# The attention maximum as two rows of a stacked operand, with the score groups first in each half round

## The chip, the core and the metric

The kernel runs on one core of one Trainium2 chip. The core has five engines with queues of their own: TensorE (PE in the rows), VectorE (DVE), ScalarE (ACT), GpSimd (POOL) and SyncE (SP). Each works through its instructions in order; between engines there are only semaphores. A DMA is issued by an engine's queue and moves its data beside the engines. The metric is the device time in microseconds of one execution.

## What is computed

The reference is one decoder layer with three parts, each followed by a layer norm: a state-space mixer, an attention in which the queries come from `x` and the keys and values from a context, and a mixture of eight experts of which each token uses two. The change lies in the attention alone.

```python
# x, ctx: (32, 128, 128); 16 heads of 8 channels
xq, xk, xv = proj(x, wq), proj(ctx, wk), proj(ctx, wv)
scores = einsum('bhqd,bhkd->bhqk', xq, xk) / sqrt(HD)
scores = where(causal, scores, -inf)
probs = softmax(scores)
out = einsum('bhqk,bhkd->bhqd', probs, xv).transpose(0, 2, 1, 3).reshape(b, s, DM)
out = einsum('bsd,ed->bse', out, wo)
x = layernorm(x + out)
```

## The kernel before

Three phases follow one another. The mixer works on pairs of sequences, 16 pairs in all. Then comes the attention with its layer norm and the routing of the tokens, again pair by pair. Then the experts work through 72 tiles of 128 tokens, and at the end the two parts of each token are added, normalised and written out.

**The attention.** A round is one pair `n`, a half round is one sequence `j` (0 or 1) of the pair. `rounds_of_pairs` calls `half(n, p, turn, j, has)` for each engine; `p` is `n % 2`, and `has(k)` says whether pair `n + k` exists. Each engine's order is written out by hand in its own `half`, and it is the order of its queue. A half round works on several sequences at once:

- the *score groups* `S_(0)` to `S_(3)` (`scores`, L823 and L826) for the next sequence: for four heads at a time, a causal mask and then queries against keys, into a bank of 128 queries x 4 x 128 keys. VectorE takes the maximum over the keys (`reduce_max`, L1400), from two banks in turn;
- the *transposed groups* `T_(0)` to `T_(3)` (`scores_T`, L844 to L849) for the current sequence: the same scores with keys on the partitions, less the maximum of each query, from which ScalarE takes the exponentials (`exps`, L1147) into `pT`;
- `values` (L860, L864) for the sequence before: the exponentials against the values and against ones, which gives the sums of the softmax. ScalarE inverts the sums (`invert`, L1154 and L1156), VectorE multiplies (`normalise`, L1423), TensorE projects (`out_proj`, L875), VectorE adds the result to `x` (`residual`, L1428).

Precision is kept by parts: queries and keys are cut into bf16 parts by `split_qk` on VectorE, written to a scratch in DRAM and read back as `stack[p][0]` (queries) and `stack[p][1]` (keys), 72 rows on the partitions with all products of parts that count (`spread` and `restack` on SyncE). The maximum is negated and cut into two bf16 parts by `split_max`, turned by TensorE (`turn_max`, L834) and copied out by VectorE (`copy_nmT`, L1417) to `nm_T`, 128 x 128. In a transposed group each head then has two matmuls: keys against queries with 72 rows (L848), and `sel_max`, which picks the two parts of this head out of `nm_T`, with 128 rows (L849).

**Around it.** In the first half of a round the rows of the pair two rounds back are transposed for the router (`turn_x2`, L884, which waits for ScalarE's `copy_row`, L1162 and L1163), ScalarE copies the result (L1173) and `logits` (L890) multiplies it. Also in the first half, the queries, keys and values of the pair two rounds ahead are begun: four transposes (`front_tr`, L696) and the products (`front_qk`, L705); `front_v` (L712) follows in the second half, with `split_qk` (L1359 to L1363). ScalarE copies the rows for the router at the end of each second half.

The queue of TensorE in a half round is, before the change:

```python
S_(0); turn_x2 (j = 0); T_(0); S_(1); counts (j = 1); logits (j = 0)
T_(1); front_v (j = 1); S_(2); values; S_(3); front_tr (j = 0)
T_(2); T_(3); front_qk (j = 0); out_proj; turn_max
```

Of the kernel before, what the change touches and what calls it, by code (L numbers as in the profile page):

```python
# [35 lines left out]
POOLN = 5 * 2 + 2 + 4 + 4 + 4 + 3 + 4 + 2  # L36
# [8 lines left out]
def build(nc, t, out):  # L45
# [15 lines left out]
    with ExitStack() as ctx:  # L61
# [118 lines left out]
        sel_max = sb("sel_max", [P, HEADS, P], BF16)  # L180
# [9 lines left out]
        nm_rest = [sb(f"nm_rest{j}", [P, HEADS]) for j in range(2)]  # L190
        nm_T = [sb(f"nm_T{j}", [P, P], BF16) for j in range(2)]
# [14 lines left out]
        stack = [[sb(f"stack{p}{s_}", [KROWS, 2, HEADS, S], BF16) for s_ in range(2)] for p in range(2)]  # L206
# [58 lines left out]
        s_aprep = sem("act_prep")  # L265
# [23 lines left out]
        nm_s, nmT_ps, nmT_r = sem("nm_split"), sem("nmT_ps"), sem("nmT_r")  # L289
# [5 lines left out]
        c3, rw_ld, rw_t = sem("consts3"), sem("rw_loaded"), sem("rw_turned")  # L295
# [96 lines left out]
        def _(sp):  # L392
# [32 lines left out]
            def spread(n, p, k):  # L425


                sp.wait_ge(q_st, 3 * n + 3)
                w = scr[p]
                sp.dma_start(w[0, 0:2 * NPART, :, :].rearrange("i r s -> r i s"),  # L430
                             qk_part[p][:, 0, :, :, :].rearrange("r j i s -> r (j i) s")).then_inc(scr_w[p], 16)
                for j in range(2):
                    for slot, parts_ in ((0, NPART), (NPART, 2)):
                        sp.dma_start(w[1, 5 * j + slot:5 * j + slot + parts_, :, :].rearrange("i r s -> r i s"),
                                     qk_part[p][:, 1, j, 0:parts_, :]).then_inc(scr_w[p], 16)
                sp.wait_ge(scr_w[p], k * 80 + 80)

            def restack(n, p, j):
# [3 lines left out]
                for s_ in range(NPART):  # L442
                    for a, first in ((0, NPART * j), (1, 5 * j + s_)):
                        sp.dma_start(stack[p][a][24 * s_:24 * s_ + 24, j, :, :],
                                     scr[p][a, first:first + NPART, :, :].rearrange("i (d h) s -> (i d) h s", h=HEADS)).then_inc(st_ld[p][j], 16)

# [64 lines left out]
        def _(pool):  # L511
# [31 lines left out]
            const(sel_max[:, :, :], [(ALU.not_equal, -HEADS * i, [[-1, HEADS], [0, P]], 1, 1.0) for i in range(NMAX)], 0.0)  # L543
# [116 lines left out]
        def _(pe):  # L660
# [21 lines left out]
            pe.transpose(bank[5][:, 0:NE], rw_nat[:, :], ident[0:NE, 0:NE]).then_inc(rw_t, 1)  # L682
# [133 lines left out]
            def scores(n, p, j, g, k):  # L816
# [7 lines left out]
                for q in range(HG):  # L824
                    h = HG * g + q
                    last = pe.matmul(b[:, q * P:(q + 1) * P], stack[p][0][:, j, h, :], stack[p][1][:, j, h, :],  # L826
# [3 lines left out]
            def turn_max(n, j):  # L830
                m = n * 2 + j
                pe.wait_ge(nm_s, m * 3 + 3)
# [4 lines left out]
            def scores_T(n, p, j, g):  # L837

                m = n * 2 + j
                if g == 0:  # L840
                    pe.wait_ge(nmT_r, m + 1)
# [3 lines left out]
                for q in range(HG):  # L845
                    h = HG * g + q
                    o = b[:, q * P:(q + 1) * P]
                    pe.matmul(o, stack[p][1][:, j, h, :], stack[p][0][:, j, h, :], start=False, stop=False)  # L848
                    last = pe.matmul(o, sel_max[:, h, :], nm_T[j][:, :], start=False, stop=(q == HG - 1))  # L849
                last.then_inc(t_ps, 1)  # L850

            def values(n, p, j):
# [3 lines left out]
                pe.wait_ge(v_r, n + 1)  # L856
                wait(pe, an_r, m)
# [45 lines left out]
            def half(n, p, turn, j, has):  # L903
# [19 lines left out]
                T_(0)  # L923
                S_(1)
                if j == 1 and has(-2):
                    counts(n - 2, p)
                if j == 0 and has(-2):
                    logits(n - 2, p)
                T_(1)
                if j == 1 and has(1) and has(-1):  # L930
                    front_v(n + 1, 1 - p)
                S_(2)
                if bef:
                    values(bn, (1 - p) if j == 0 else p, bj)
# [81 lines left out]
        def _(act):  # L1016
# [6 lines left out]
            nc.scalar.activation(a_neg[:, :], a_log[:, :], ACT.Exp).then_inc(s_aprep, 1)  # L1023
# [68 lines left out]
            act.wait_ge(rw_t, 1)  # L1092
# [64 lines left out]

            def copy_row(n, p, turn):
# [7 lines left out]
            def half(n, p, turn, j, has):  # L1166
                bn, bj = (n - 1, 1) if j == 0 else (n, 0)
                cur, bef = has(0), has(0 if j else -1)
                if j == 1 and has(2) and has(0):
# [4 lines left out]
                if cur:  # L1174
                    exps(n, j, 0)
                    exps(n, j, 1)
# [6 lines left out]
                if cur:  # L1183
                    exps(n, j, 2)
                    exps(n, j, 3)
# [50 lines left out]
        def _(dve):  # L1236
# [50 lines left out]
            dve.wait_ge(s_aprep, 1)  # L1287
# [115 lines left out]
            def split_max(n, j):  # L1403
# [4 lines left out]
                dve.wait_ge(nm_s, m * 3 + 1)  # L1408
# [67 lines left out]
            def half(n, p, turn, j, has):  # L1476
# [160 lines left out]
```

## Time and profile before

| | |
|---|---|
| median of 3 runs | 765.55 us (765.15 to 767.73) |
| the profiled execution | 767.41 us |
| its span, first to last instruction | 765.6 us |
| TensorE's mean granted clock | 0.960 of full speed |
| PE busy | 666.7 us, 87% of the span |
| PE weight loads busy | 579.1 us, 76% |
| DVE busy | 469.3 us, 61% |
| ACT busy | 368.6 us, 48% |
| POOL busy | 289.7 us, 38% |

Weight loads of TensorE run beside its matmuls and have a row of their own, PEld. Matmuls are pipelined, so a matmul's duration is longer than its distance to the next one. SPq and ACTq are DMA issues on those queues. In the attention phase, from about 199 to 480 us, the pairs follow one another in rounds of one length.

### The profile page before, as it was taken

What the parts mean: (1) busy time and instruction counts of PE and PEld (TensorE: products, weight loads), DVE (VectorE), ACT (ScalarE), POOL (GpSimd) and SP (SyncE); (2) the same over time, 40 slices, a digit from 0 to 9 for tenths busy, and PEclk for the clock granted to TensorE, in tenths of its full rate; (3) what the DMA queues carried; (4) which work ended last, traced back from release to release, by engine and by line L of the source; (5) the groups of instructions that cost most, each with busy time, mean ns of one, the idle gap of its engine ahead of it and who ended that gap; (6) DMA issues with size and microseconds to landing.
All of it is one profiled execution on the core that took longest, in us unless ns stands there. A gap on an engine that the chain in (4) does not pass through costs nothing.

```text
span 765.6 us, 22082 instructions
## 1 busy us (share of the span) xinstructions
PE 666.7 (87%) x7006; PEld 579.1 (76%) x7070; DVE 469.3 (61%) x1697; ACT 368.6 (48%) x925; POOL 289.7 (38%) x456
## 2 busy tenths in 40 slices
PE   5999999999599999999999998769999999999930
PEld 5998888888477777777777777648888888888820
DVE  3656666666656777777777786564454544444435
ACT  2454444445144544544455445365555554555516
POOL 8455565554200322222332232422333433433433
PEclk9999999999799999999999999689999999999975
DMA  7899996000675445445555440361111111111145
GB/s 199 132 187 181 179 179 120 0 0 14 160 197 130 118 121 136 126 126 132 134 140 132 112 105 16 108 200 40 41 45 45 41 43 47 41 41 48 31 144 203
DMA packets 116617, 80.30 MB, mean 105 GB/s; under 512 B 42072, under 2 KB 105440, under 8 KB 116576
## 3 DMA queue, kind: packets, MB, share of 16 engines
q1 hardware_dynamic: 111072, 68.68, 41.1%
q0 software_dynamic: 4352, 8.99, 4.0%
q10 hardware_dynamic: 1152, 2.10, 0.7%
q8 instruction: 25, 0.41, 0.2%
q14 instruction: 16, 0.13, 0.1%
HBM read 40.06 MB, written 37.57 MB: 101 GB/s over the span
## 4 chain that ended last, share of the span: by engine, by line
PE 67%; DVE 13%; issue 8%; ACT 5%; DMA 3%; SPq 1%; DVEq 1%; ACTq 0%; POOL 0%; POOLq 0%
PE bank L994 13%; PE bank L1010 8%; PE bank L1001 5%; PE bank L848 3%; PE bank L741 3%; PE bank L722 3%; PE bank L849 3%; PE bank L826 3%; PE bank L860 3%; PE bank L844 2%; PE bank L864 2%; DVE xr L1343 2%; PE bank L778 2%; ACT f_o L1229 2%; DVE stats L1334 2%
## 5 line engine op out<-in xcount | busy, mean ns | idle before, releaser
L1147 ACT ACTIVATE pT<-bank 128x512 f32<-128x512 f32 x128 | 76.4, 597 | 70.6 <-PE bank L849 66.6
L1400 DVE TENSOR_REDUCE mx<-bank 128x4 f32<-128x512 f32 x128 | 86.4, 688 | 37.2 <-PE bank L826 20.9
L994 PE MATMUL bank<-w_all,xeh 128*128 x288 | 108.9, 419 | 0.1
L330 POOL TENSOR_TENSOR spare_pool<-minus_half 1x1 f32<-1x1 f32 x88 | 16.1, 183 | 207.5 <-DVE y_out L1572 118.1
L645 POOL DMA_INDIRECT parts<-y_out,part_i x72 | 70.8, 983 | 31.8 <-issue 30.5
L1010 PE MATMUL bank<-w_all,hT 128*128 x576 | 76.3, 275 | 0.9 <-DVE y_out L1572 0.9
L848 PE MATMUL bank<-stack 72*128 72x128 bf16 x512 | 73.7, 221 | 2.2 <-issue 0.2
L849 PE MATMUL bank<-nm_T,sel_max 128*128 128x128 bf16 x512 | 73.6, 221 | 0.0
L1010 PEld LDWEIGHTS bank<-w_all,hT 128*128 128x128 f32 x576 | 70.0, 192 | 1.3 <-issue 1.3
L625 POOL DMA_INDIRECT slots<-row,slot_i x64 | 62.7, 979 | 19.5 <-issue 19.2
L1565 DVE TENSOR_TENSOR hid<-sg,bank 128x512 f32<-128x512 f32 x72 | 49.5, 688 | 29.3 <-ACT sg L1216 26.4
L994 PEld LDWEIGHTS bank<-w_all,xeh 128*128 128x128 f32 x288 | 54.7, 190 | 11.2 <-issue 0.8
L1221 ACT ACTIVATE hT<-bank 128x512 f32<-128x512 f32 x72 | 43.0, 597 | 41.6 <-PE bank L1001 41.6
L849 PEld LDWEIGHTS bank<-nm_T,sel_max 128*128 128x128 bf16 x512 | 50.6, 99 | 15.6 <-issue 0.6
L826 PE MATMUL bank<-stack 72*128 72x128 bf16 x512 | 50.8, 222 | 9.8 <-DVE mx L1400 4.2
L994 PE MATMUL bank<-w_all,xel 128*128 x144 | 56.9, 395 | 0.0
L826 PEld LDWEIGHTS bank<-stack 72*128 72x128 bf16 x512 | 40.4, 99 | 16.2 <-issue 1.4
L1001 PEld LDWEIGHTS bank<-ident,hid 128*128 128x128 f32 x288 | 34.3, 140 | 22.5 <-issue 15.4
L1001 PE MATMUL bank<-ident,hid 128*128 128x128 f32 x288 | 44.0, 275 | 8.2 <-issue 8.2
L848 PEld LDWEIGHTS bank<-stack 72*128 72x128 bf16 x512 | 50.4, 98 | 0.3
L1209 ACT ACTIVATE xeh<-bank 128x128 fp32r<-128x128 f32 x72 | 20.0, 277 | 60.3 <-DVE y_out L1572 58.8
L599 POOL TENSOR_TENSOR v_eps<-mv,eps_pool 128x2 f32<-128x2 f32 x32 | 6.4, 198 | 110.7 <-DVE mv L1337 110.7
(256 smaller groups left out, 1799.2 us busy)
## 6 DMA issues: line engine op xcount, KB each, us to landing
stack<-scr SPq DMA_DIRECT2D x192, 96.0 KB
slots<-pad_rows SPq DMA_DIRECT2D x8, 2145.0 KB, 31.9
xs_in<-slots SPq DMA_DIRECT2D x72, 65.0 KB, 1.8
y_in<-parts SPq DMA_DIRECT2D x16, 256.0 KB, 5.6
scr<-qk_part SPq DMA_DIRECT2D x16, 192.0 KB, 2.3
scr<-qk_part SPq DMA_DIRECT2D x32, 96.0 KB, 2.4
x_nat<-in_x_dram SPq DMA_DIRECT2D x8, 256.0 KB, 4.7
a_in<-x_nat SPq DMA_DIRECT2D x16, 128.0 KB
```

The lines of the kernel that those rows point to most:

```text
L625: nc.gpsimd.indirect_dma_start(out=slots, out_offset=bass.IndirectOffsetOnAxis(ap=slot_i[p][:, 2 * j + k:2 * j + k + 1], axis=0), in_=row[ ...
L645: nc.gpsimd.indirect_dma_start(out=parts, out_offset=bass.IndirectOffsetOnAxis(ap=part_i[q][:, 0:1], axis=0), in_=y_out[q][:, :], in_offse ...
L826: last = pe.matmul(b[:, q * P:(q + 1) * P], stack[p][0][:, j, h, :], stack[p][1][:, j, h, :], start=False, stop=(q == HG - 1))
L848: pe.matmul(o, stack[p][1][:, j, h, :], stack[p][0][:, j, h, :], start=False, stop=False)
L849: last = pe.matmul(o, sel_max[:, h, :], nm_T[j][:, :], start=False, stop=(q == HG - 1))
L994: last = pe.matmul(b[:, :], xx[q][:, :], mine[:, w + part, :], start=(z_ == 0), stop=(z_ == 2))
L1001: last = pe.transpose(bank[3][:, c * P:(c + 1) * P], hid[q % 2][:, c * P:(c + 1) * P], ident[:, :])
L1010: last = pe.matmul(bank[4][:, 0:D], hT[q % 2][:, c * P:(c + 1) * P], mine[:, 0, c * P:(c + 1) * P], start=(c == 0), stop=(c == FC - 1))
L1147: nc.scalar.activation(pT[j][:, g, :], bank[4 + g % 2][:, :], ACT.Exp, scale=HD ** -0.5).then_inc(p_r, 1)
L1221: nc.scalar.activation(hT[q % 2][:, :], bank[3][:, :], ACT.Copy).then_inc(m_hT, 1)
L1400: nc.vector.tensor_reduce(mx[j][:, HG * g:HG * g + HG], bank[2 + g % 2][:, :].rearrange("p (h k) -> p h k", h=HG), AX_X, ALU.max).then_inc ...
L1565: nc.vector.tensor_tensor(hid[q % 2][:, :], sg[q % 2][:, :], bank[2][:, :], ALU.mult).then_inc(m_hid, 1)
```

## The change

The two parts of the negated maximum become two more rows of the stacked operands. On the side of the keys these rows hold ones, written once per buffer by SyncE. On the side of the queries they hold the maximum, brought there in each half round by a DMA that ScalarE issues, after ScalarE (no longer VectorE) has copied the turned maximum out of its bank. The matmuls with `sel_max` fall away, and so does one of three steps of `split_max`. A transposed group now waits for this DMA (`max_ld`). On TensorE all four score groups stand ahead of the four transposed groups, and `out_proj` and `turn_max` stand among these; ScalarE's and VectorE's orders are changed to suit. Some semaphores are merged.

```diff
-        sel_max = sb("sel_max", [P, HEADS, P], BF16)
-        nm_T = [sb(f"nm_T{j}", [P, P], BF16) for j in range(2)]
+        nm_T = [sb(f"nm_T{j}", [NMAX * HEADS, P], BF16) for j in range(2)]
-        stack = [[sb(f"stack{p}{s_}", [KROWS, 2, HEADS, S], BF16) for s_ in range(2)] for p in range(2)]
+        stack = [[sb(f"stack{p}{s_}", [KROWS + NMAX, 2, HEADS, S], BF16) for s_ in range(2)] for p in range(2)]
...
 SyncE, spread
                 sp.wait_ge(q_st, 3 * n + 3)
+                if isinstance(n, int) and n < 2:
+                    ones_beside(p)
...
+            def ones_beside(p):
+                sp.dma_start(stack[p][1][KROWS:KROWS + NMAX, :, :, :].rearrange("r j h s -> r (j h) s"),
+                             ones_rows[0:NMAX, None, 0:S].to_broadcast([NMAX, 2 * HEADS, S])).then_inc(max_ld[p], 16)
...
 GpSimd
-            const(sel_max[:, :, :], [(ALU.not_equal, -HEADS * i, [[-1, HEADS], [0, P]], 1, 1.0) for i in range(NMAX)], 0.0)
...
 TensorE, scores_T
                 if g == 0:
-                    pe.wait_ge(nmT_r, m + 1)
+                    pe.wait_ge(max_ld[j], 16 * n + 32)
+                    if isinstance(n, int) and n == 0 and j == 0:
+                        pe.wait_ge(max_ld[1], 16)
...
-                    o = b[:, q * P:(q + 1) * P]
-                    pe.matmul(o, stack[p][1][:, j, h, :], stack[p][0][:, j, h, :], start=False, stop=False)
-                    last = pe.matmul(o, sel_max[:, h, :], nm_T[j][:, :], start=False, stop=(q == HG - 1))
+                    last = pe.matmul(b[:, q * P:(q + 1) * P], stack[p][1][:, j, h, :], stack[p][0][:, j, h, :],
+                                     start=False, stop=(q == HG - 1))
...
 TensorE, values
+                pe.wait_ge(nmT_r, m + 2 if not isinstance(m, int) else min(m + 2, NB))
...
 TensorE, half
                 S_(0)
                 if j == 0 and has(-2):
                     turn_x2(n - 2, p)
-                T_(0)
+                if j == 1 and has(1) and has(-1):
+                    front_v(n + 1, 1 - p)
                 S_(1)
+                if j == 0 and has(-2):
+                    logits(n - 2, p)
                 if j == 1 and has(-2):
                     counts(n - 2, p)
-                if j == 0 and has(-2):
-                    logits(n - 2, p)
-                T_(1)
-                if j == 1 and has(1) and has(-1):
-                    front_v(n + 1, 1 - p)
-                S_(2)
                 if bef:
                     values(bn, (1 - p) if j == 0 else p, bj)
-                S_(3)
+                S_(2)
                 if fronts:
                     front_tr(*pair_at(n, p, turn, 2))
-                T_(2)
-                T_(3)
+                S_(3)
+                T_(0)
+                T_(1)
+                if bef:
+                    out_proj(bn, bj)
                 if fronts:
                     front_qk(n + 2, p)
-                if bef:
-                    out_proj(bn, bj)
+                T_(2)
                 if nxt:
                     turn_max(np_, nj)
+                T_(3)
...
 ScalarE
+            def place_max(n, p, j, k):
+                m = n * 2 + j
+                act.wait_ge(nmT_ps, m + 1)
+                if not isinstance(n, int) or n >= 1:
+                    act.wait_ge(max_ld[j], 16 * n + 16)
+                nc.scalar.activation(nm_T[j][:, :], bank[6][0:NMAX * HEADS, 2 * P:2 * P + P // 2].bitcast(BF16), ACT.Copy).then_inc(nmT_r, 1)
+                act.wait_ge(nmT_r, m + 1)
+                act.dma_start(stack[p][0][KROWS:KROWS + NMAX, j, :, :], nm_T[j][:, :]).then_inc(max_ld[j], 16)
...
 ScalarE, half
-                if cur:
-                    exps(n, j, 0)
-                    exps(n, j, 1)
                 if j == 1 and has(1) and has(-1):
                     copy_v(n + 1, 1 - p)
                 if bef:
...
                 if cur:
-                    exps(n, j, 2)
-                    exps(n, j, 3)
+                    for g in range(HG - 1):
+                        exps(n, j, g)
+                if nxt:
+                    place_max(nbuf[0], nbuf[1], 0 if j else 1, nbuf[2])
+                if cur:
+                    exps(n, j, HG - 1)
...
 VectorE, split_max
-                nc.vector.scalar_tensor_tensor(out=nm_rest[j][:, :], in0=mx[j][:, :], scalar=-1.0, in1=nm_part[j][:, 0, :],
+                nc.vector.scalar_tensor_tensor(out=nm_part[j][:, 1, :], in0=mx[j][:, :], scalar=-1.0, in1=nm_part[j][:, 0, :],
                                                op0=ALU.mult, op1=ALU.subtract).then_inc(nm_s, 1)
-                dve.wait_ge(nm_s, m * 3 + 2)
-                nc.vector.tensor_copy(nm_part[j][:, 1, :], nm_rest[j][:, :]).then_inc(nm_s, 1)
-            def copy_nmT(n, j):
-                m = n * 2 + j
-                dve.wait_ge(nmT_ps, m + 1)
-                nc.vector.tensor_copy(nm_T[j][:, :], bank[6][:, 2 * P:2 * P + P // 2].bitcast(BF16)).then_inc(nmT_r, 1)
...
 VectorE, half
                     route_top(n - 2, p)
-                if nxt:
-                    reduce_max(np_, nj, 2)
                 if j == 1 and has(-1):
                     ln_norm(n - 1, 1 - p, NPAIR)
                 if nxt:
+                    reduce_max(np_, nj, 2)
                     reduce_max(np_, nj, 3)
                 if bef:
                     normalise(bn, bj)
                 if nxt:
                     split_max(np_, nj)
-                    copy_nmT(np_, nj)
```

## Rows read from the trace of the kernel before

**Rows 1.** Windows: microseconds, busy time (instructions) by engine, granted clock, DMA share, GB/s.

```profile
300.00:400.00 100.00, 93.62 (x1527) 77.57 (x1552) 75.10 (x302) 49.69 (x126) 28.18 (x41) 1.00 0.48 125
```

**Rows 2.** The chain of waits, longest pieces: start, microseconds, what.

```profile
262.49 0.92 PE bank L705 x4
...
438.14 0.92 PE bank L705 x4
```

**Rows 3.** The chain of waits in one first half round.

```profile
307.94 0.35 PE bank L884 x2
...
308.97 0.22 PE bank L823
...
309.41 0.40 PE bank L890 x4
...
310.95 1.01 PE bank L860 x32
311.96 0.87 PE bank L864 x32
...
313.38 0.44 PE bank L696 x4
313.83 0.22 PE bank L844
...
314.51 0.21 PE bank L844
...
315.19 0.92 PE bank L705 x4
316.11 0.22 PE bank L875 x2
316.33 0.07 PE bank L834
```

**Rows 4.** Waits from 240 to 460 us: in total, times, longest.

```profile
PEld bank L823 <- DVE mx L1400: 5.0, 12, 0.6
...
PEld bank L884 <- ACT row L1163: 3.5, 7, 0.6
PE bank L884 <- ACT row L1163: 2.5, 7, 0.5
```

**Rows 5.** Timeline at the end of a second half: start, microseconds, engine, line.

```profile
305.29 0.22 PE L849 MATMUL bank<-nm_T,sel_max 128*128 128x128 bf16 x1
...
305.55 1.28 ACT L1147 ACTIVATE pT<-bank 128x512 f32<-128x512 f32 x2 [0.81 <-PE bank L849]
...
307.86 0.43 PE L884 MATMUL bank<-ident,row 128*128 128x128 f32 x2
...
308.33 0.38 ACT L1173 ACTIVATE x2T<-bank 128x256 f32<-128x256 f32 x1 [0.60 <-PE bank L884]
```

**Rows 6.** Timeline of VectorE in a second half.

```profile
317.54 0.69 DVE L1400 TENSOR_REDUCE mx<-bank 128x4 f32<-128x512 f32 x1 [0.17 <-DVE both L1455]
...
321.08 1.28 DVE L1400 TENSOR_REDUCE mx<-bank 128x4 f32<-128x512 f32 x2
...
323.39 0.28 DVE L1423 TENSOR_TENSOR att<-bank,inv 128x128 f32<-128x128 f32 x1
```

**Rows 7.** Groups of ScalarE, 200 to 460 us: busy, mean ns; idle before.

```profile
L1154 ACT ACTIVATE inv<-bank 128x128 f32<-128x128 f32 x28 | 7.8, 277 | 51.5 <-PE bank L864 49.7 <-issue 1.8
```

**Rows 8.** Timeline of ScalarE at the end of the kernel.

```profile
748.68 0.38 ACTq L1233 DMA_DIRECT2D out_dram<-f_o  x1
749.12 1.65 ACT L1229 ACTIVATE f_o<-fin,f_b,f_r 128x128 f32<-128x128 f32 x4 [0.47 <-DVE f_b L1601]
```

**Rows 9.** Line L434, the scratch writes that SyncE issues: issue to landing.

```profile
DMA to landing us min/median/max: 1.8/2.1/4.1
```

**Rows 10.** Windows of 2 us ahead of the first scores (columns as in rows 1).

```profile
194.00:196.00 2.00, 0.69 (x7) 0.63 (x6) 1.96 (x7) 0.62 (x3) 1.63 (x4) 1.00 0.60 178
...
200.00:202.00 2.00, 0.39 (x1) 0.13 (x2) 1.65 (x4) 0.00 (x0) 0.32 (x1) 0.50 0.91 200
```

More of the change, by code:

```diff
@@ L33 @@
 NEG = -30000.0
-POOLN = 5 * 2 + 2 + 4 + 4 + 4 + 3 + 4 + 2
+POOLN = 5 * 2 + 2 + 4 + 4 + 4 + 4 + 2
 POOL1 = 18
@@ L189, in build @@
         nm_part = [sb(f"nm_part{j}", [P, P // HEADS, HEADS], BF16) for j in range(2)]
-        nm_rest = [sb(f"nm_rest{j}", [P, HEADS]) for j in range(2)]
-        nm_T = [sb(f"nm_T{j}", [P, P], BF16) for j in range(2)]
+        nm_T = [sb(f"nm_T{j}", [NMAX * HEADS, P], BF16) for j in range(2)]
         pT = [sb(f"pT{j}", [P, HG, HG * P]) for j in range(2)]
@@ L264, in build @@
         s_prep = sem("dve_prep")
-        s_aprep = sem("act_prep")
         s_xtr = sem("x_transposed")
@@ L288, in build @@
         s_ps, red = sem2("s_ps"), sem("red")
-        nm_s, nmT_ps, nmT_r = sem("nm_split"), sem("nmT_ps"), sem("nmT_r")
+        nm_s, nmT_ps, nmT_r, max_ld = sem("nm_split"), sem("nmT_ps"), sem("nmT_r"), sem2("max_rows_loaded")
         t_ps, p_r, pv_ps = sem("t_ps"), sem("p_r"), sem("pv_ps")
@@ L294, in build @@
         early_done = sem("early_phases_done")
-        c3, rw_ld, rw_t = sem("consts3"), sem("rw_loaded"), sem("rw_turned")
+        c3, rw_ld = sem("consts3"), sem("rw_loaded")
         pad_w = sem("pad_rows_written")
@@ L681, in _ @@
             pe.wait_ge(rw_ld, 16)
-            pe.transpose(bank[5][:, 0:NE], rw_nat[:, :], ident[0:NE, 0:NE]).then_inc(rw_t, 1)
+            pe.transpose(bank[5][:, 0:NE], rw_nat[:, :], ident[0:NE, 0:NE]).then_inc(s_wT, 1)
             pe.wait_ge(s_prep, PREP)
@@ L825, in scores @@
                     h = HG * g + q
-                    last = pe.matmul(b[:, q * P:(q + 1) * P], stack[p][0][:, j, h, :], stack[p][1][:, j, h, :],
+                    last = pe.matmul(b[:, q * P:(q + 1) * P], stack[p][0][0:KROWS, j, h, :], stack[p][1][0:KROWS, j, h, :],
                                      start=False, stop=(q == HG - 1))
@@ L831, in turn_max @@
                 m = n * 2 + j
-                pe.wait_ge(nm_s, m * 3 + 3)
+                pe.wait_ge(nm_s, m * 2 + 2)
                 wait(pe, an_r, m - 1)
@@ L1022, in _ @@
             act.wait_ge(s_w, 16 * 7)
-            nc.scalar.activation(a_neg[:, :], a_log[:, :], ACT.Exp).then_inc(s_aprep, 1)
+            nc.scalar.activation(a_neg[:, :], a_log[:, :], ACT.Exp)
             def hi(n, p):
@@ L1091, in _ @@
                 nc.scalar.activation(dst, src, ACT.Copy).then_inc(s_wTr, 1)
-            act.wait_ge(rw_t, 1)
+            act.wait_ge(s_wT, 5)
             nc.scalar.activation(rw_T[:, :], bank[5][:, 0:NE], ACT.Copy).then_inc(s_wTr, 1)
@@ L1168, in half @@
                 cur, bef = has(0), has(0 if j else -1)
+                nxt = has(1 if j else 0)
+                nbuf = pair_at(n, p, turn, 1 if j else 0)
                 if j == 1 and has(2) and has(0):
@@ L1286, in _ @@
             nc.vector.tensor_scalar(dt_half[:, :, :], dt_v[:, :, :], 0.5, None, ALU.mult).then_inc(s_dt, 1)
-            dve.wait_ge(s_aprep, 1)
             nc.vector.scalar_tensor_tensor(out=dt_a[:, :, :], in0=dt_v[:, :, :], scalar=-1.0,
@@ L1407, in split_max @@
                 nc.vector.tensor_scalar(nm_part[j][:, 0, :], mx[j][:, :], -1.0, None, ALU.mult).then_inc(nm_s, 1)
-                dve.wait_ge(nm_s, m * 3 + 1)
-                nc.vector.scalar_tensor_tensor(out=nm_rest[j][:, :], in0=mx[j][:, :], scalar=-1.0, in1=nm_part[j][:, 0, :],
+                dve.wait_ge(nm_s, m * 2 + 1)
+                nc.vector.scalar_tensor_tensor(out=nm_part[j][:, 1, :], in0=mx[j][:, :], scalar=-1.0, in1=nm_part[j][:, 0, :],
                                                op0=ALU.mult, op1=ALU.subtract).then_inc(nm_s, 1)
-                dve.wait_ge(nm_s, m * 3 + 2)
-                nc.vector.tensor_copy(nm_part[j][:, 1, :], nm_rest[j][:, :]).then_inc(nm_s, 1)
-            def copy_nmT(n, j):
-                m = n * 2 + j
-                dve.wait_ge(nmT_ps, m + 1)
-                nc.vector.tensor_copy(nm_T[j][:, :], bank[6][:, 2 * P:2 * P + P // 2].bitcast(BF16)).then_inc(nmT_r, 1)
             def normalise(n, j):
```

## The prediction

> **What bounds the kernel now.** I read the windows first, then the chain of waits, then the timelines of single engines, because the question is what one round of the attention loop waits for. The window in the middle of the attention phase shows TensorE busy for 93.62 of 100 us, VectorE for 75.10 and ScalarE for 49.69, at a granted clock of 1.00 [rows 1]. So TensorE seems to be the bound, with little room. The chain of waits gives the length of a round: the projection of queries and keys (L705) is on it once per pair, and ten rounds lie between 262.49 and 438.14 us, so a round takes 17.57 us [rows 2]. The chain also prices the steps [rows 3]: a score group (mask and four heads) takes 309.41 - 308.97 = 0.44 us, a transposed group with its eight matmuls 314.51 - 313.83 = 0.68, of which 0.22 is the mask, so one matmul costs (0.68 - 0.22) / 8 = 0.058.
>
> The remaining 6% are waits with names [rows 4]. Over the twelve to thirteen rounds of that window, the transposes of the rows (L884) waited for ScalarE's row copy 3.5 us by the weight loads and 2.5 us by the matmuls, up to 0.6 us each time. The reader should see in them that ScalarE, idle half of the time, is already the last to arrive at the start of each first half. The scores also wait for the reductions (L1400), 5.0 us in twelve waits.
>
> **The change, part by part.** *Removed on TensorE:* 16 matmuls of the maximum per half (L849). At 0.058 us that is 0.93 us a half and 1.86 a round; a transposed group falls to 0.22 + 4 x 0.058 = 0.45 us. If nothing else waited, a round would take 15.7 us. Two more rows of a stacked operand cost nothing: the 72-row matmuls of a score group take (0.44 - 0.22) / 4 = 0.055 us each, and where 72-row and 128-row ones alternate it is 0.058 [rows 3].
>
> *Moved on TensorE:* all score groups now stand ahead of all transposed groups. ScalarE's exponentials therefore move to the end of the half. So do those behind which ScalarE's queue holds the row copy, and the first work of the next half waits for that copy. I follow one round in three stretches.
>
> Stretch A runs from the first score group of a second half to the end of its third transposed group. VectorE must reduce four groups there, and between them do layer-norm work and the split of the next queries and keys. Before, it goes from the first reduction at 317.54 to the normalisation at 323.39, 5.85 us, with hardly a gap [rows 6]. The same list stands in the new queue, with the layer-norm step one place earlier, and the output projection, now ahead of the third transposed group, waits for its end. The sum: score group 0.44, 0.20 until the result is seen (last matmul of a group issued at 305.29, its 0.06 over at 305.35, exponential at 305.55 [rows 5]), 5.85, the normalisation 0.28, about 0.1 to reach TensorE (an estimate, half of that 0.20), projection 0.22, third group 0.45: 7.54 us. TensorE's own work there is well below that, so here the removed matmuls buy only waiting.
>
> Stretch B runs from the end of the third transposed group to the transposes of the rows in the next first half. ScalarE does the third exponential (0.20 until seen), the new copy of the turned maximum, a wait for this copy, the issue of the DMA, the fourth exponential, the small exponential, the row copy. The copy is bounded by the nearest eviction, 128x128 in 277 ns [rows 7]; fewer partitions don't shorten it in any row, so 0.28. The issue of a DMA on ScalarE's queue is in the trace at the end of the kernel: 0.38 us from 748.68, and the next activation starts at 749.12, so 0.44 [rows 8]. Exponential 0.60, copy 0.28, issue with its edges 0.44 and about 0.05 for the wait: 1.37 us from the third to the fourth. From the start of the fourth exponential (second of a pair of 1.28 us, so at 305.55 + 0.68 = 306.23) to the transposes at 307.86 are 1.63 us before, and these steps don't change [rows 5]. Sum 0.20 + 1.37 + 1.63 = 3.20 us. In this time TensorE has the turn of the maximum 0.07, the last transposed group 0.45 and a score group 0.44, together 0.96. It then stands still for 2.24 us, where before it stood about (3.5 + 2.5) / 12 = 0.5 [rows 4]. Behind the waiting transposes the whole queue is held: scores, logits, values. VectorE waits with it, for the next scores.
>
> Stretch C runs from there to the first score group of the second half. It is TensorE's work: transposes 0.35, score group 0.44, a wait of 0.11 for ScalarE's copy (the copy begins 0.47 after the transposes and takes 0.38 [rows 5], and 0.05 to be seen), logits 0.40, values 1.01 + 0.87, score group 0.44, four transposes 0.44, score group 0.44, two transposed groups 0.90, projection 0.22, queries and keys 0.92, third group 0.45, turn 0.07, fourth group 0.45 [rows 3]. One wait comes in: the last reduction starts 0.64 after its score group's start, the normalisation 1.28 - 0.69 = 0.59 after that [rows 6], and it needs 0.28 + 0.1, together 1.61; the score group and the two transposed groups cover 1.34, all but 0.27. Sum 7.78 us.
>
> A round is 7.54 + 3.20 + 7.78 = 18.52 us, against 17.57: 0.95 us more. TensorE's work fell by 1.86, and its waits grew by 2.81.
>
> *Added: the DMA of two rows.* It is issued 0.20 + 0.60 + 0.28 + 0.05 = 1.13 us after the third group. The nearest first use is that of the second half: 0.52 us to its first score group, from there 0.64 + 3.54 + 0.69 until the second reduction is over (321.08 - 317.54 = 3.54 [rows 6]), then the last score group 0.44, so 5.3 us: it has 0.52 + 5.3 - 1.13 = 4.7 us to land. The scratch writes of this phase land in 1.8 to 4.1 us [rows 9]. I take the median 2.1 and cost it nothing; the cover is the four score groups and the values. Were it to land later, TensorE would wait for the excess in every second half. For a first half the cover is 3.20 + 4.50 (stretch C up to its transposed groups) - 1.13 = 6.6 us.
>
> *Removed on VectorE:* the copy out of the turn and one of three small steps of the split. They come behind the normalisation that TensorE waits for, so they buy nothing in stretch A. *Added on SyncE:* two DMAs of ones, one for each of the first two pairs; by the 0.38 us of [rows 8] some 0.4 us each on the queue ahead of the first scratch writes, so up to 0.8 us at the start of the phase. The constant that GpSimd no longer builds is made long before the attention; nothing waits for it.
>
> **Sum.** The late row copy meets the first halves of pairs 2 to 15, so 14 times: 14 x 0.95 = 13.3 us. Start: up to 0.8 us for the ones, and as much back in the two rounds without row transposes; I take 0. End: the last half's exponentials now all follow its values, where two of the four ran beside them: a pair is 1.28 us [rows 5]. Together +14.6. The profiled execution took 767.41 us with a span of 765.6; it becomes 782.0. The median of the runs shown is 765.55, 1.9 below, so I predict 780.
>
> Bounds of the unknown costs: if copy and issue cost ScalarE nothing in sequence, stretch B is 0.77 shorter, a round costs 0.18 and the whole 4 us: 769. If the issue takes 1 us longer than at the kernel's end, 14 us more: 794. I take the middle values, since the issue has a row of its own engine. The forecast's own range is 772 to 792.
>
> **Rivals.** *TensorE stays the bound (faster).* Place: the row copy in ScalarE's queue. If it were done when the first score group ends, as nearly now, and VectorE's 5.85 us were cut by earlier scores, the 1.86 us a round would be kept: 16 x 1.86 = 30 us, 736. It decides in favour of faster once the stand in stretch B falls from 2.24 below 2.24 - 0.95 = 1.29 us. Against it: even a free copy and issue leave 1.47, and VectorE works through its 5.85 us, not waiting for scores [rows 6]. Chance 0.07.
>
> *Nothing measurable.* The stand just at that point, with copy and issue overlapped and 0.2 us saved elsewhere: 763 to 768. Chance 0.06.
>
> *The rows land late.* If the two rows, behind SyncE's restacking, take 6 us in place of 2.1, the second half waits 1.3 us more and the first half nothing: 15 x 1.3 = 20 us on top, 800. For it: landings reach 4.1 in this phase. Against it: the cover is longer than any landing shown. The Trainium skill, "DMA: Bandwidth & Descriptors", Specifications, calls transfers below 512 B slow, and the pieces here are 256 B; no row of the trace prices that. Chance 0.10.
>
> *The clock falls.* With TensorE working under 80% of a round, its granted clock could go from 1.00 (2.4 GHz) to 0.50 (1.2 GHz), as it stood at 200 us, where TensorE had little to do [rows 10]. If 3 us of work a round ran at half clock, 3 us more in each of 14: 823. The Trainium skill, "TensorE: Matmul & The Clock Gate", HAM oscillation, has a kernel that throttles at each wait of its loop. Against it: at 194 to 196 us TensorE worked a third of the time and the clock was still 1.00, and the new round has some 14 us of work around a stand of 2.2. Chance 0.07.
>
> **How the numbers follow.** Forecast 0.70, the four rivals 0.07, 0.06, 0.10 and 0.07. Within 0.3% (2.3 us) of 765.55 is what a measurement of this kernel can hardly tell from no change. Faster 0.07, same 0.06, slower 0.87. The range leaves out the faster and the same cases and most of the clock's: 770 to 797.
>
> **What the profile after would show.** Right: no L849-like matmuls with the maximum, transposed groups of 0.45 us; a round near 18.5 us; the row transposes waiting for ScalarE's row copy about 2.2 us in each of 14 rounds; the output projection of the second half waiting for the normalisation; TensorE busy near (0.936 x 17.57 - 1.86) / 18.52 = 79% at clock 1.00. Wrong: transposed groups waiting for the DMA of the two rows, a clock below 1.00 in the loop, or row transposes that start right behind the first score group, with a round below 17 us.

## The result, and the profile after

The changed kernel takes 816.72 us (median of 4 runs, 815.68 to 819.69) against 766.40 before (4 runs on the same chip): a ratio of 1.0658 [1.0633, 1.0683], 50 us slower. I had forecast slower, for a reason that the profile then showed, the late row copy, but by 14.6 us only: 780, with a range up to 797. In this part come the rows of the new profile, in the order in which the prediction used those of before.

The page of the changed kernel: its first rows, and TensorE's granted clock in 40 slices of the span, in tenths. The attention lies from about the tenth to the 26th.

```profile
span 813.6 us, 21165 instructions
...
PE 678.2 (83%) x6557; PEld 572.9 (70%) x6558; DVE 458.2 (56%) x1633; ACT 368.4 (45%) x957; POOL 283.7 (35%) x453
...
PEclk9999999998899999889998899879999999999975
```

The window in the middle of the attention, to be read beside [rows 1]: length, busy time (instructions) of PE, PEld, DVE, ACT and POOL, granted clock, DMA share, GB/s.

```profile
300.00:400.00 100.00, 82.42 (x1121) 64.53 (x1125) 57.31 (x227) 41.28 (x114) 25.03 (x35) 0.88 0.45 107
```

TensorE is busy for eleven of the hundred microseconds less, and the clock, which was 1.00, is 0.88. More is seen in windows that run from the transposes of the rows (L889) of one round to those of the next; four of twelve, and the sum over all twelve as one window:

```profile
302.20:322.86 20.66, 16.95 (x238) 13.28 (x238) 12.53 (x49) 8.74 (x24) 5.01 (x7) 0.92 0.48 115
322.86:345.07 22.21, 18.50 (x237) 14.24 (x238) 12.21 (x48) 8.74 (x24) 5.01 (x7) 0.83 0.41 98
345.07:366.63 21.56, 17.89 (x237) 13.94 (x238) 12.53 (x49) 8.74 (x24) 5.02 (x7) 0.86 0.47 107
366.63:387.31 20.68, 16.99 (x238) 13.13 (x238) 12.14 (x48) 8.74 (x24) 5.01 (x7) 0.92 0.45 108
...
240.48:493.02 252.54, 208.66 (x2844) 162.11 (x2844) 147.70 (x575) 104.88 (x288) 56.20 (x79) 0.89 0.44 105
```

A round takes 252.54 / 12 = 21.05 us, against 17.57 [rows 2] and 18.52 forecast. Eight of the twelve have a clock of 0.92 and take 20.3 to 20.9 us, four have 0.83 to 0.86 and take 21.6 to 22.3. The work is the same in all of them (237 or 238 matmuls). Where the clock falls is seen in windows of one microsecond, around the transposes at 345.07:

```profile
342.00:343.00 1.00, 0.81 (x10) 0.52 (x8) 0.18 (x1) 0.65 (x2) 0.00 (x0) 1.00 0.00 0
343.00:344.00 1.00, 0.00 (x0) 0.00 (x0) 0.00 (x0) 0.48 (x1) 0.00 (x0) 1.00 0.50 156
344.00:345.00 1.00, 0.00 (x0) 0.00 (x0) 0.50 (x3) 1.00 (x6) 0.00 (x0) 0.59 0.68 141
345.00:346.00 1.00, 0.93 (x4) 0.59 (x5) 0.81 (x2) 0.22 (x2) 0.18 (x1) 0.50 0.72 175
...
350.00:351.00 1.00, 1.00 (x21) 0.58 (x14) 0.00 (x0) 0.00 (x0) 0.88 (x1) 0.50 0.88 156
351.00:352.00 1.00, 1.00 (x10) 0.76 (x10) 0.42 (x1) 0.59 (x2) 0.00 (x0) 0.99 0.78 202
```

TensorE stands still, the clock goes from 1.00 to 0.50 about a microsecond before the end of the stand, and stays there for 6.8 us, nearly all of them busy. In ten of the twelve rounds it falls later, 0.8 to 1.5 us behind the start of the transposes, with TensorE busy again. So it is around those at 366.63:

```profile
367.00:368.00 1.00, 0.97 (x10) 0.68 (x8) 1.00 (x2) 0.38 (x1) 0.98 (x1) 1.00 0.86 176
368.00:369.00 1.00, 1.00 (x22) 0.91 (x25) 0.92 (x10) 0.00 (x0) 0.70 (x2) 0.54 0.81 152
...
371.00:372.00 1.00, 1.00 (x20) 0.53 (x13) 0.00 (x0) 0.25 (x1) 0.84 (x1) 0.75 0.83 177
```

In eight rounds the low clock lasts 3.4 us and in four 6.8 us. TensorE's timeline shows the place around 345.07, instruction by instruction (start, duration, line, shapes, how many; in brackets the idle time before and what ended it):

```profile
341.71 0.22 PE L837 MATMUL bank<-ident_bf,nm_part 128*128 128x128 bf16 x1
...
342.43 0.39 PE L829 MATMUL bank<-stack 72*128 72x128 bf16 x4
345.07 0.69 PE L889 MATMUL bank<-ident,row 128*128 128x128 f32 x2 [2.26 <-ACT row L1178]
...
347.31 1.94 PE L865 MATMUL bank<-pT,v_pad 128*32 128x128 f32 x32
...
357.70 1.08 PE L865 MATMUL bank<-pT,v_pad 128*32 128x128 f32 x32 [0.43 <-ACT pT L1152]
```

The last score group ends, and the transposes wait 2.26 us for ScalarE's row copy. The first group of values behind them takes 1.94 us; the same group in the second half, at full clock, takes 1.08. ScalarE's timeline over the stand shows what it does meanwhile:

```profile
341.91 0.60 ACT L1152 ACTIVATE pT<-bank 128x512 f32<-128x512 f32 x1 [0.76 <-PE bank L852]
342.40 0.25 ACT L1169 ACTIVATE nm_T<-bank 32x128 bf16<-32x128 bf16 x1
342.68 0.63 ACTq L1171 DMA_DIRECT2D stack<-nm_T  x1
343.52 0.60 ACT L1152 ACTIVATE pT<-bank 128x512 f32<-128x512 f32 x1 [0.87 <-ACT nm_T L1169]
...
344.83 0.19 ACT L1178 ACTIVATE row<-place 128x2 f32 x1
```

Third exponential, copy of the turned maximum, issue of the DMA, fourth exponential, and only then the rows. The list of waits from 240 to 500 us (in total, times, longest) gives the sums:

```profile
PE bank L889 <- ACT row L1178: 28.9, 13, 2.5
...
PE bank L880 <- DVE att L1433: 7.3, 22, 0.5
```

The view of the line that issues the new DMA (shortest, median and longest issue in ns, then who waited for its landing):

```profile
L1171 ACTq DMA_DIRECT2D stack<-nm_T x32: 621/622/1263, 206.0 to 521.9; - x32
...
who waited for it (us, times):
  PEld bank L849: 0.4, 1
  PE bank L849: 0.2, 1
```

The transposes waited 28.9 us in 13 rounds, 2.22 us each, where [rows 4] had 2.5 us in seven. The output projection now waits for the normalisation, 0.3 us each time. For the new DMA, TensorE waited once.

### The profile page after: what moved, and what is told of

The parts are those of the page before. It is cut to its first block, busy times and chain, and to the rows that moved or that the text cites. A ratio compares the mean times of both kernels' runs of the same rounds, so it can differ in the third digit from the quotient of the medians.

```text
span 813.6 us, 21165 instructions
## 1 busy us (share of the span) xinstructions
PE 678.2 (83%) x6557; PEld 572.9 (70%) x6558; DVE 458.2 (56%) x1633; ACT 368.4 (45%) x957; POOL 283.7 (35%) x453
## 4 chain that ended last, share of the span: by engine, by line
PE 61%; DVE 16%; issue 9%; ACT 6%; DMA 3%; SPq 2%; ACTq 2%; DVEq 1%; POOL 0%; POOLq 0%
PE bank L999 13%; PE bank L1015 8%; PE bank L1006 4%; PE bank L865 4%; DVE mx L1417 3%; PE bank L744 3%; PE bank L869 3%; PE bank L725 3%; PE bank L826 2%; PE bank L829 2%; PE bank L880 2%; ACT f_o L1247 2%; PE bank L781 2%; DVE stats L1351 2%; PE bank L895 1%
## 5 line engine op out<-in xcount | busy, mean ns | idle before, releaser
L1152 ACT ACTIVATE pT<-bank 128x512 f32<-128x512 f32 x128 | 72.9, 596 | 81.7 <-PE bank L852 57.8
L327 POOL TENSOR_TENSOR spare_pool<-minus_half 1x1 f32<-1x1 f32 x88 | 16.2, 184 | 230.7 <-DVE y_out L1580 117.4
L826 PE MATMUL bank<-mask_q,ident_bf 128*128 128x512 bf16 x128 | 53.0, 414 | 9.9 <-DVE mx L1417 5.9
L829 PEld LDWEIGHTS bank<-stack 72*128 72x128 bf16 x512 | 42.5, 103 | 18.6 <-issue 4.6
L829 PE MATMUL bank<-stack 72*128 72x128 bf16 x512 | 53.2, 229 | 0.0
L865 PE MATMUL bank<-pT,v_pad 128*32 128x128 f32 x1024 | 46.6, 339 | 7.3 <-ACT pT L1152 6.9
L852 PEld LDWEIGHTS bank<-stack 74*128 74x128 bf16 x512 | 39.7, 97 | 17.5 <-issue 0.5
L1159 ACT ACTIVATE inv<-bank 128x128 f32<-128x128 f32 x32 | 8.9, 278 | 90.8 <-PE bank L869 90.8
L852 PE MATMUL bank<-stack 74*128 74x128 bf16 x512 | 49.8, 219 | 0.0
```

What stands on the lines that cost most here:

```text
L826: pe.matmul(b[:, :], ident_bf[:, :], mask_q[:, :, :], start=True, stop=False)
L829: last = pe.matmul(b[:, q * P:(q + 1) * P], stack[p][0][0:KROWS, j, h, :], stack[p][1][0:KROWS, j, h, :], start=False, stop=(q == HG - 1))
L852: last = pe.matmul(b[:, q * P:(q + 1) * P], stack[p][1][:, j, h, :], stack[p][0][:, j, h, :], start=False, stop=(q == HG - 1))
L865: pe.matmul(bank[6][32 * g:32 * g + 32, 0:P], v_pad[p][j][:, g, 32 * q:32 * q + 32], pT[j][:, g, q * P:(q + 1) * P], start=(q == 0), stop= ...
L1152: nc.scalar.activation(pT[j][:, g, :], bank[4 + g % 2][:, :], ACT.Exp, scale=HD ** -0.5).then_inc(p_r, 1)
```

## The experiments

My theory: the order on ScalarE makes the row copy late; TensorE stands for it; the stand costs time by itself and takes the clock down. The rivals: the clock falls because the loop has less TensorE work in it, whatever the waits; the new order costs little, and the rows and their DMA do the harm. Each experiment is compared with the kernel before on its own chip.

**Work in the stand (e1_fill).** The changed kernel, with ten matmuls whose result nothing uses between the first score group and the transposes of a first half. They stand behind a wait for the split on VectorE, which reads the bank that they overwrite, and they end about when the row copy does.

```diff
                 S_(0)
                 if j == 0 and has(-2):
+                    if has(0):
+                      pe.wait_ge(q_st, ...)
+                      for _ in range(10):
+                        pe.matmul(bank[1][:, :], ident_bf[:, :], mask_q[:, :, :], start=True, stop=True)
                     turn_x2(n - 2, p)
```

> The changed kernel with ten matmuls of the mask (512 columns, 0.21 us each at full clock, results unused) put on TensorE's queue between the first score group and the row transposes of every first half, where it stands still for 2.3 to 2.4 us. Theory S (the stand lets the granted clock fall, and the half clock behind it is the part of the loss that the prediction left out): the clock stays at 1.00 through the loop, the round falls from 21.05 to about 18.9 us, and the time from 817 to some 787 us, though TensorE has 2.1 us more to do in each round. Theory L (the clock falls for another reason, such as the other waits of the round, or the loss is VectorE's): the time stays within 5 us of 817 or grows.

Measured: 791.99 us, ratio 1.0333 [1.0305, 1.0360]. More work made the changed kernel 25 us faster. A window of this kernel, two rows of its chain of waits, ten rounds apart, and its timeline:

```profile
300.00:400.00 100.00, 89.83 (x1305) 67.48 (x1326) 64.61 (x257) 45.67 (x125) 28.43 (x39) 1.00 0.49 123
```

```profile
266.76 0.86 PE bank L708 x4
...
457.31 0.87 PE bank L708 x4
```

```profile
333.26 0.22 PE L837 MATMUL bank<-ident_bf,nm_part 128*128 128x128 bf16 x1
...
334.20 2.32 PE L930 MATMUL bank<-mask_q,ident_bf 128*128 128x512 bf16 x10
336.62 0.44 PE L889 MATMUL bank<-ident,row 128*128 128x128 f32 x2
```

The clock is 1.00 and a round takes 190.55 / 10 = 19.06 us. The rows come just as late (the transposes start 3.36 us after the third transposed group's end, 333.26 to 336.62, as in the changed kernel, 341.71 to 345.07). So of the 3.48 us by which the change made a round longer, 1.49 are there at full clock, and 1.99 are the clock's.

**The rows early (e2_rows_early).** The changed kernel, with ScalarE's row copy ahead of the exponentials of the second half.

```diff
                 if bef:
                     invert(bn, bj)
+                if j == 1 and has(-1):
+                    copy_row(*pair_at(n, p, turn, -1))
...
-                if j == 1 and has(-1):
-                    copy_row(*pair_at(n, p, turn, -1))
```

> The changed kernel with one move on ScalarE's queue: the row copy of the second half stands ahead of the exponentials, behind the inversion, where ScalarE is idle for 1.3 us. Theory S: the wait of the row transposes goes, a wait of about 1 us for the copy of the turned rows comes in ahead of the logits, the clock stays at 1.00, the round is about 17.7 us and the time 765 to 775 us. Theory L: the late row copy is not what holds the round, and the time stays above 800 us.

Measured: 771.18 us, ratio 1.0067 [1.0042, 1.0093]. Two lines moved take back 45 of the 50 us. Window and waits (240 to 500 us):

```profile
300.00:400.00 100.00, 83.21 (x1344) 66.80 (x1362) 69.61 (x268) 48.83 (x138) 26.35 (x39) 1.00 0.52 127
```

```profile
PE bank L895 <- ACT x2T L1190: 15.3, 16, 1.1
...
PE bank L889 <- ACT row L1178: 0.9, 1, 0.9
```

TensorE is about as little busy as in the changed kernel, 83.21 against 82.42, and its clock is 1.00. That weakens the rival in which less work takes the clock down, but doesn't end it, since in the changed kernel the low clock itself lengthens the work; e3_order_alone, next, ends it. A new wait takes the place of the old one: the logits stand for ScalarE's copy of the transposed rows, 1 us a round, since the exponentials stand ahead of that copy in its queue. These waits of about 1 us left the clock at 1.00 from 240 to 480 us.

**The order without the rows (e3_order_alone).** The changed kernel, but with the matmuls of `sel_max`, `nm_T` of 128 partitions (copied by ScalarE), no ones and no DMA.

```diff
-                    last = pe.matmul(b[:, q * P:(q + 1) * P], stack[p][1][:, j, h, :], stack[p][0][:, j, h, :],
-                                     start=False, stop=(q == HG - 1))
+                    o = b[:, q * P:(q + 1) * P]
+                    pe.matmul(o, stack[p][1][0:KROWS, j, h, :], stack[p][0][0:KROWS, j, h, :], start=False, stop=False)
+                    last = pe.matmul(o, sel_max[:, h, :], nm_T[j][:, :], start=False, stop=(q == HG - 1))
...
-                act.dma_start(stack[p][0][KROWS:KROWS + NMAX, j, :, :], nm_T[j][:, :]).then_inc(max_ld[j], 16)
```

> The new order alone: the queues of the changed kernel, but the maximum enters by the matmuls with sel_max as before, copied out by ScalarE, with no rows in the operand and no DMA. Theory O (the order makes the loss: the row copy is behind the exponentials): TensorE still stands about 1.5 us ahead of the row transposes; the time is 785 to 795 us if the clock bears that, 805 to 825 if it falls. Theory R (the DMA of the rows makes the loss): 760 to 770 us.

Measured: 799.89 us, ratio 1.0465 [1.0419, 1.0511]. Two neighbouring rounds, and the transposes at the end of each:

```profile
296.90:315.99 19.09, 16.56 (x266) 13.72 (x270) 12.48 (x49) 8.83 (x24) 5.01 (x7) 1.00 0.49 125
315.99:336.61 20.62, 18.03 (x266) 15.01 (x270) 12.14 (x48) 8.94 (x24) 5.02 (x7) 0.92 0.42 105
```

```profile
315.99 0.43 PE L888 MATMUL bank<-ident,row 128*128 128x128 f32 x2 [1.22 <-ACT row L1173]
...
336.61 0.44 PE L888 MATMUL bank<-ident,row 128*128 128x128 f32 x2 [1.15 <-ACT row L1173]
```

The order alone makes seven tenths of the loss. TensorE is busier here than in e2_rows_early, 16.56 of 19.09 us or 87%, and yet the clock falls in five of the twelve rounds from 240.00 to 476.32: that ends the rival in which less work takes it down. The time came out between the two that the expectation sets against each other.

The other three tenths come with the rows. At full clock a round here, 18.9 to 19.1 us, is as long as that of e1_fill, which lacks the matmuls with `sel_max`, but that is two differences that cancel. In the round of 18.92 us from 240.00 the stretch from the end of the third transposed group to the transposes is this:

```profile
256.43 0.22 PE L837 MATMUL bank<-ident_bf,nm_part 128*128 128x128 bf16 x1
...
258.92 0.44 PE L888 MATMUL bank<-ident,row 128*128 128x128 f32 x2 [1.15 <-ACT row L1173]
```

It takes 2.49 us against 3.36 in e1_fill, because without a DMA to issue ScalarE starts its fourth exponential 0.74 us behind the third (256.63 to 257.37), not 1.61. The rest of the round is 16.43 us against 15.70. So the removed matmuls shorten a round by some 0.7 us of their 1.86, and the issue of the new DMA, with its waits, takes back 0.87. It also makes most of the difference between a stand of 1.2 us and one of 2.25, and behind the longer ones the clock falls in every round.

**The kernel before with late rows (e4_late_rows).** Three ScalarE copies that nothing uses, ahead of the row copy.

```diff
...
                 if j == 1 and has(-1):
+                    for k in range(3):
+                        nc.scalar.activation(delay[:, k, :, :], mask_q[:, :, :], ACT.Copy)
                     copy_row(*pair_at(n, p, turn, -1))
```

> The kernel before with three idle copies of 512 columns (about 0.6 us each) on ScalarE's queue ahead of the row copy, so that TensorE stands some 2.3 us in each of 14 rounds instead of 0.5, with all its matmuls as before. Theory S: the clock falls behind each stand here too; 14 x (1.8 + 2.1) us more, about 820 us. Theory L (a stand of this length alone doesn't lower the clock, it needs the thinner loop of the changed kernel): 14 x 1.8 us more, about 791 us.

Measured: 829.33 us, ratio 1.0838 [1.0801, 1.0875]. Two rounds, and the transposes ahead of each:

```profile
302.30:321.45 19.15, 16.56 (x266) 13.65 (x270) 12.77 (x52) 10.34 (x25) 5.48 (x8) 1.00 0.45 119
...
429.36:451.69 22.33, 19.43 (x265) 15.90 (x270) 12.92 (x52) 10.34 (x25) 5.47 (x8) 0.84 0.40 101
```

```profile
302.30 0.44 PE L885 MATMUL bank<-ident,row 128*128 128x128 f32 x2 [1.91 <-ACT row L1164]
...
429.36 0.44 PE L885 MATMUL bank<-ident,row 128*128 128x128 f32 x2 [1.90 <-ACT row L1164]
```

With no part of the change in it, late rows alone make the kernel slower than the change did; of the two times expected, the higher is the nearer. The stands came out shorter than the 2.3 us expected, 1.45 to 2.2 us. Behind nine of the twelve from 238.76 to 475.39 the clock fell, mostly for 6.8 us and twice for 10.2. The two rows also show what I can't explain: after stands of the same length, the clock fell behind one and not behind the other.

**The waits mended (e5_waits_moved).** The changed kernel with the row copy and the small exponential ahead of the exponentials, the copy of the maximum behind the fourth one, the logits behind the values, and VectorE's routing, but for the copy of the logits, behind `split_max`.

```diff
 TensorE
-                if j == 0 and has(-2):
-                    logits(n - 2, p)
...
                     values(bn, (1 - p) if j == 0 else p, bj)
+                if j == 0 and has(-2):
+                    logits(n - 2, p)
                 S_(2)
+                S_(3)
                 if fronts:
                     front_tr(*pair_at(n, p, turn, 2))
-                S_(3)
...
 VectorE
-                    route_top(n - 2, p)
+                    route_lg(n - 2, p)
...
                     split_max(np_, nj)
+                if j == 0 and has(-2):
+                    route_top(n - 2, p)
```

> The changed kernel with the order mended: row copy and small exponential ahead of the exponentials on ScalarE, the copy and DMA of the maximum behind the fourth exponential, logits behind the values and the four transposes behind the score groups on TensorE, and on VectorE only the copy of the logits ahead of the third reduction, the rest of the routing behind the split of the maximum. By theory S the gain of the removed matmuls is there and was only covered by waits: no stand at the row transposes or logits, clock 1.00, a round of about 16.2 us instead of 17.57, so 14 x 1.3 us below the kernel before: some 746 us. If the rows of the DMA come too late now that it is issued about 0.6 us later (theory D), transposed groups wait for it and the time is 765 us or more.

Measured: 750.26 us, ratio 0.9780 [0.9751, 0.9809], and a round of 16.11 us (L708 on the chain at 309.67 and, seven rounds later, at 422.43), where 746 and 16.2 were expected.

**The split moved too (e6_split_early).** As e5_waits_moved, with the split of the next queries and keys taken out of VectorE's second half, where the reductions wait behind it, and put at the end of its first half, and ScalarE's first part of it moved ahead with it.

```diff
 ScalarE, half
-                if j == 1 and has(2) and has(0):
-                    first_part(*pair_at(n, p, turn, 2))
...
+                        if g == 2 and j == 0 and has(2):
+                            first_part(*pair_at(n, p, turn, 2))
...
 VectorE
-                if j == 1 and has(2) and has(0):
-                    split_qk(n + 2, p)
...
+                if j == 0 and has(2) and has(0):
+                    split_qk(n + 2, p)
```

> The same, with the first part of the next queries and keys between ScalarE's second and third exponential of the first half, and their split at the end of VectorE's first half instead of between the first two reductions of the second. If VectorE's stretch of 5.85 us is what still holds the second half, the round falls by another 0.5 us to about 15.7 and the time to some 737 us; if not, it stays at that of the run before.

Measured: 744.36 us, ratio 0.9698 [0.9669, 0.9727], the fastest of all, 5.9 us below e5_waits_moved where 9 were expected (746 to 737). A window, then waits (240 to 460 us):

```profile
300.00:400.00 100.00, 92.90 (x1484) 73.27 (x1485) 77.68 (x303) 54.46 (x153) 30.78 (x44) 1.00 0.58 142
```

```profile
PE bank L880 <- DVE att L1431: 9.3, 14, 0.8
...
PE bank L849 <- DMA stack<-nm_T: 0.8, 2, 0.4
```

The waits of the scores for the reductions, 10.2 us of this stretch in e5_waits_moved, are down to 2.7; those of the output projection are up from 6.3 to 9.3.

**The kernel before with its rows early (e7_before_rows_early).** To see how much of that belongs to the row copy: the kernel before, with row copy and small exponential ahead of the third and fourth exponential.

```diff
...
+                if j == 1 and has(-1):
+                    copy_row(*pair_at(n, p, turn, -1))
                 if j == 0 and has(2) and has(0):
                     copy_aT(n + 2, p)
                 if cur:
                     exps(n, j, 2)
                     exps(n, j, 3)
...
-                if j == 1 and has(-1):
-                    copy_row(*pair_at(n, p, turn, -1))
```

> The kernel before with the row copy and the small exponential ahead of ScalarE's third and fourth exponential of the second half. The wait of 0.5 us at the row transposes goes: 12 to 14 rounds of 17.1 us, 759 us. If the third exponential comes late by it, up to 0.9 us a round is lost in its place and the time is 766 to 775 us.

Measured: 758.83 us, ratio 0.9886 [0.9853, 0.9918]. The waits of [rows 4] for the row copy were worth about a per cent.

**The mended order without the rows (e8_mended_order_alone).** The edit of e3_order_alone, made to e6_split_early.

```diff
-                if isinstance(n, int) and n < 2:
-                    ones_beside(p)
...
+                    o = b[:, q * P:(q + 1) * P]
+                    pe.matmul(o, stack[p][1][0:KROWS, j, h, :], stack[p][0][0:KROWS, j, h, :], start=False, stop=False)
+                    last = pe.matmul(o, sel_max[:, h, :], nm_T[j][:, :], start=False, stop=(q == HG - 1))
```

> The fastest version so far (order mended, split early, 0.970 of the kernel before) with the maximum brought in as before, by 16 matmuls a half with sel_max, copied out by ScalarE, without rows in the operand and without their DMA. If TensorE bounds this order, the 16 x 0.058 us a half come back: 32 x 0.93 = 30 us more at the most, about 774 us; if waits hold part of the round, less, down to 750 us. At or below 744 us the operand rows and their DMA would be worth nothing.

Measured: 750.25 us, ratio 0.9791 [0.9765, 0.9817]. The window:

```profile
300.00:400.00 100.00, 97.65 (x1608) 82.63 (x1632) 75.06 (x293) 54.92 (x146) 30.02 (x42) 1.00 0.54 136
```

Here TensorE is the bound, 97.65 of 100 us. Against it the rows and their DMA are worth about (0.9791 - 0.9698) x 766 = 7 us, not the 30 that 16 rounds of 1.86 would give: with them TensorE is busy for 92.90, and the difference is waits, first of all of the output projection.

## Why the prediction was right about the late row copy and wrong about the clock

*The late row copy: right.* Forecast were a stand of 2.24 us in 14 rounds and 79% busy; measured 2.22 on average, and 82% in the window, with the low clock lengthening the work. In e2_rows_early, moving this copy alone gives back 45 of the 50 us.

*The clock: the step that failed.* I costed all stretches at 1.00, put the work behind the stand at nothing extra, and gave the fall of the clock a chance of 0.07. That term is half of the loss. My argument was that at 194 to 196 us TensorE worked a third of the time at 1.00 [rows 10], and that the new round has some 14 us of work around its stand. Neither protected it. [Rows 10] themselves held the contrary a few microseconds on, 0.50 at 200 us, and I took that for a matter of little work, not of a stand. The trace of the kernel before has a stand of the forecast length right ahead of that fall:

```profile
198.99 0.39 PE L826 MATMUL bank<-stack 72*128 72x128 bf16 x4 [2.23 <-DMA stack<-scr]
```

Whether the stand or the little work took the clock down there isn't shown, but this row was the nearest to the case, and the prediction leaves it out. e1_fill prices the clock: 816.72 - 791.99 = 25 us, 1.99 in each round. The rival's own working (3 us lost a round) was above what the eight rounds at 0.92 lost, 20.66 - 19.06 = 1.6, and near the 2.5 to 3.2 of the other four. Its 823 us was nearer than my 780, in part by luck: it had 42 us for the clock where 25 were measured, and lacked the 11.5 us that the next two paragraphs find. The Trainium skill, "TensorE: Matmul & The Clock Gate", HAM oscillation, describes a kernel whose clock drops at each wait of its loop; the trace agrees, with a fall to 0.50 at each of the twelve stands, in the stand or up to 1.5 us behind it.

*The round at full clock: somewhat too short.* e1_fill gives 19.06 against my 18.52. Stretch A took 7.68 (325.58 to 333.26) against 7.54, B 3.36 against 3.20, and C, the remainder, 8.02 against 7.78. In B the size that was off is known: the issue of the DMA, which I took at 0.38 from [rows 8], takes 0.62, and from the third exponential to the fourth are 1.61 us in place of 1.37. In A and C the output projection, which starts behind a wait, takes 0.32 each time (332.50 to 332.82 and 342.52 to 342.84) where I had 0.22. The rest of the excess I did not follow. All of it makes 14 x 0.54 = 7.6 us.

*The ends.* e1_fill is 26.1 us above the kernel before, of which 14 x 1.49 = 20.9 lie in the rounds. From the first L708 of the loop to the third, two rounds, its chain has 35.89 us and that of before 32.60; less one round's 1.49, the start costs 1.8 where I had 0. By difference the last pairs cost 3.4 where I had 1.3. What they spend it on was not followed. Together: 14.6 forecast, 7.6 for the longer round, 3.9 for the ends and 25 for the clock make 51 us; 50 were measured.

*The DMA of the two rows: right that it is hidden.* TensorE's matmuls waited for it 0.2 us in the whole phase. But 2.1 us, the median of [rows 9], was too low a price: where the chain of waits shows it, in e5_waits_moved, the landing comes 4.62 us behind the copy:

```profile
303.60 4.62 DMA stack<-nm_T
```

I had worked out a cover of 4.7 us, so at such a price it is hidden by luck more than by the sum. The cover held in the changed kernel; in the mended order, which is shorter, the wait begins to appear.

*The removed matmuls: right that they buy mostly waiting.* e3_order_alone prices them: some 0.7 us of the 1.86 shorten a round, where my sum has 0.88 (five transposed groups shorter by 0.23 each, less the wait of 0.27 that comes in). The issue on ScalarE's queue with its waits, 0.49 in my sum and 0.87 here, takes it back.

*Open.* Why one stand is followed by 6.8 us at 0.50 and the next by 3.4, and why in e3_order_alone and e4_late_rows stands of one length sometimes leave the clock alone, no run here tells. In the changed kernel the four long falls are those that came earliest, from 0.9 us ahead of the start of the transposes to 0.9 behind it; that is an observation and no cause. Nor was it tried how short a stand must be to leave the clock alone always.

## What to carry to other kernels

When an order is changed, follow the last instruction of every other queue that something at the start of the next round waits for: here a copy for the router, with no part in the change, decided most of the loss. A stand of two microseconds on a busy TensorE must be costed twice, once as itself and once as the work behind it at half clock, and if it can't be removed, matmuls that nobody needs can pay for themselves. Work taken from the engine that seems the bound is worth only what its next wait leaves of it, so mend the waits first and price the removal on the mended order.

## What the runs showed of the hardware

- The granted clock went from 1.00 (2.4 GHz) to 0.50 (1.2 GHz) at stands of 2.0 to 2.5 us in a loop in which TensorE was otherwise busy, in each of twelve rounds, and stayed there for 3.4 or 6.8 us; ten matmuls of 0.23 us each in the stand kept it at 1.00. At stands of 1.0 to 1.2 us it fell in five of twelve rounds (e3_order_alone), at stands of 1.45 to 2.2 us in nine of twelve (e4_late_rows).
- The issue of a DMA of 8 KB in pieces of 256 B took 0.62 us on ScalarE's queue, where the store of the result at the kernel's end took 0.38 [rows 8].
